# A scan-based FHN recurrence: three sweeps with p by triangular products, and the residual in one bank

## The chip, the cores and the metric

One Trainium2 chip, 8 cores; each core runs the same program on one of 8 batch rows, and no data pass between cores. The metric is the device time of the slowest core, in microseconds (us).

## What is computed

For a batch row, x has T = 128 steps of N = 256 features and cond is one row of 256. With q = p = cond at the start, each step takes one classical Runge-Kutta step (DT = 0.01) of

```
dq = q - q ** 3 / 3.0 - p + drive + tanh(q) @ coupling.T + bias
dp = EPSILON * (q + ALPHA - BETA * p)
x = x + attn(trace of q)            # layernorm, causal attention with one head, o_proj, residual
x = x + ffn(cond2_attn(x, cond))    # attention over features with head 1 of 16, then a SwiGLU of 1024
```

with the row of x as drive, EPSILON = 0.08, ALPHA = 0.7, BETA = 0.8.

## The kernel before

Features lie on partitions, in two chunks of 128; time lies along the free axis, so an array of all states is 128 x 2 x 128, written 128x256. Nothing loops over the 128 steps. The recurrence is solved as a whole: a guess (an exponential decay of cond, line 667) is improved by **sweeps**. A sweep linearizes the step around the present q: ScalarE makes tanh (cth, L592), squares (csq, L591) and the growth factor of each step (cgrow, L594); VectorE the products of neighbours (cprod, L671) and the cubic (ccub, L688); TensorE adds up in a bank of PSUM minus p, the coupling times tanh (L820), the drive and the cubic (L793, where a scaled unit matrix `diag` is the weight); VectorE scales the sum (cadd, L708) and runs the linear recurrence of q as two scans, one for each chunk (qc, L711). p follows from q by two more scans (cpi, L704) of the sums of neighbours (csum, on GpSimd, L491), and an f16 copy (cp16, on ScalarE, L602) feeds TensorE. There are 4 sweeps (COARSE); three "miss" terms made in sweeps 2 to 4 (L690, L694, L699, L715, and GpSimd's) correct the last one.

Behind the sweeps the exact **Runge-Kutta residual** of the q found is computed in four dependent stages. Each has tanh and square on ScalarE (L623, L624), th_lo, u, base, q_st and gain on VectorE (L729 to L742), and products on TensorE in a bank of its own (L793, L798, in two f16 parts of coupling and drive, hi and lo). acc (L746 to L755) and resid_q (L758) collect them. The **correction** is a scan of the residual (dq0, L764), its effect on tanh and p (d_th L767, p_change L771, a scan dp16 L775, bank 7, resid_q2 L778) and a second scan (dq1, L782). TensorE turns q + dq1 into tokens by rows (L888, L892).

The **tail** is the layernorm (stats, L381), both attentions and the SwiGLU. GpSimd compares dq1, the change from dq0 to dq1, q and p with bounds (L559 to L573); TensorE and ScalarE count (L897, L636), and VectorE makes a flag (unsettled, L788). Only if it is raised, 128 plain Runge-Kutta steps and the tail follow. Products of weights that need no data (`fold`) are put where TensorE waits, and `keep_warm` runs products of unit matrices that nobody reads.

Each engine has one list of instructions, in the order in which its block is written (SyncE L448, GpSimd L470, ScalarE L576, VectorE L638, TensorE L790); semaphores join them. SyncE issues the input transfers.

## Time and profile before

| what | value |
|---|---|
| median of 3 runs | 70.62 us (70.59 to 70.70) |
| the profiled execution | 71.06 us |
| span of its slowest core (of 68.0 to 69.5) | 69.5 us |
| VectorE busy | 43.9 us, 63% |
| TensorE busy (products) | 48.1 us, 69% |
| ScalarE busy | 24.5 us, 35% |
| GpSimd busy | 35.9 us, 52% |

The span runs from the first to the last instruction of one core; the execution's time has what lies around it as well. Busy shares are averages over stages in which different engines are waited for, so the rows further down are read by stage: PE is TensorE, DVE VectorE, ACT ScalarE, POOL GpSimd, SP SyncE, and L588 is line 588.

### The profile page before, as it was taken

Reading aid. Unit: us, or ns where it says so; the run is one execution under the profiler, and the core shown is the slowest. Engines: PE = TensorE matmul, PEld = TensorE weight load, DVE = VectorE, ACT = ScalarE, POOL = GpSimd, SP = SyncE. Lnnn points to the kernel's source line nnn. Section 1 sums busy time; section 2 is a strip of 40 time slices with the busy share of each in tenths; the row PEclk is TensorE's granted clock in tenths of the full one; section 3 lists DMA queues with packets and bytes.
Section 4 is the critical chain, followed back from the end, with each engine's and each line's share of the span. In section 5 each row is a group of like instructions: output and inputs, shape, how many; then the busy total and the mean of one; then the engine's idle time right before and its main releaser. Section 6 shows DMA issues by size and latency. Waiting matters only on the chain.

```text
span 69.5 us, 1001 instructions; the slowest of 8 cores (68.0 to 69.5 us)
## 1 busy us (share of the span) xinstructions
PE 48.1 (69%) x322; PEld 30.4 (44%) x322; DVE 43.9 (63%) x117; ACT 24.5 (35%) x65; POOL 35.9 (52%) x69
## 2 busy tenths in 40 slices
PE   0193398959254999659596798689697989798000
...
PEclk9999999999985556999999999999999999999996
...
DMA packets 2487, 5.15 MB, mean 74 GB/s; under 512 B 928, under 2 KB 1584, under 8 KB 2224
## 3 DMA queue, kind: packets, MB, share of 16 engines
...
q8 instruction: 3, 0.05, 0.3%
q14 instruction: 4, 0.03, 0.2%
...
## 4 chain that ended last, share of the span: by engine, by line
DVE 42%; PE 25%; issue 9%; ACT 8%; DMA 7%; SPq 2%; DVEq 0%; ACTq 0%
DMA xf<-in_x_feat 7%; DVE qc L711 6%; PE psum L336 5%; DVE cpi L704 4%; DVE u L733 4%; DVE base L737 3%; PE psum L310 3%; DVE cadd L708 2%; DVE ccub L688 2%; PE psum L245 2%; DVE q_st L740 2%; ACT th L623 2%; PE psum L260 2%; DVE th_lo L729 2%; PE psum L793 2%
## 5 line engine op out<-in xcount | busy, mean ns | idle before, releaser
L245 PE MATMUL psum<-diag 128*128 128x512 f16 x38 | 12.2, 412 | 3.2 <-POOL diag L479 3.2
L245 PEld LDWEIGHTS psum<-diag 128*128 128x128 f16 x38 | 4.0, 109 | 5.3 <-POOL diag L479 3.2
L437 POOL TENSOR_TENSOR resid<-xt,qtok 128x256 f32<-128x256 f32 x1 | 0.7, 722 | 9.1 <-ACT qtok L349 9.1
L820 PE MATMUL psum<-cth,c 128*128 128x128 f16 x32 | 4.1, 276 | 1.7 <-ACT cth L592 1.5
L570 POOL TENSOR_SCALAR ok_of<-acc 128x256 f32<-128x256 f32 x4 | 4.3, 1080 | 0.3
L711 DVE TENSOR_TENSOR_SCAN qc<-cgrow,cond_u,cadd 128x128 f32<-128x128 f32 x8 | 4.2, 567 | 0.1
L491 POOL TENSOR_TENSOR csum<-qc 128x256 f32<-128x256 f32 x4 | 3.0, 752 | 2.4 <-DVE qc L711 2.4
L602 ACT ACTIVATE cp<-cpi 128x258 f16<-128x258 f32 x3 | 1.3, 417 | 8.2 <-DVE cpi L704 8.2
L820 PEld LDWEIGHTS psum<-cth,c 128*128 128x128 f16 x32 | 2.6, 121 | 3.5 <-ACT cth L592 3.3
L336 PE MATMUL psum<-w_dn,u 128*128 128x256 f32 x16 | 3.7, 384 | 0.4 <-DVE u L430 0.4
L704 DVE TENSOR_TENSOR_SCAN cpi<-next_p,cond_p,csum 128x128 f32<-128x128 f32 x6 | 3.6, 640 | 0.0
L798 PE MATMUL psum<-th_lo,c_hi 128*128 128x128 f16 x16 | 1.8, 245 | 2.3 <-DVE th_lo L729 2.3
L336 PEld LDWEIGHTS psum<-w_dn,u 128*128 128x128 f32 x16 | 3.0, 190 | 1.0 <-issue 0.6
L479 POOL TENSOR_SCALAR diag<-ident 128x128 f16<-128x128 f32 x9 | 3.1, 364 | 0.4
L623 ACT ACTIVATE th<-q_st 128x256 f32<-128x256 f32 x3 | 1.3, 417 | 5.3 <-DVE q_st L740 5.3
L592 ACT ACTIVATE cth<-qc 128x129 f16<-128x129 f32 x8 | 2.4, 304 | 1.8 <-DVE qc L711 1.6
L793 PE MATMUL psum<-cp,diag 128*128 128x256 f16 x8 | 2.0, 344 | 1.5 <-ACT cp L602 1.5
L688 DVE TENSOR_TENSOR ccub<-csq,qc 128x258 f16<-128x258 f32 x4 | 2.9, 725 | 0.1
L793 PE MATMUL psum<-drive,diag 128*128 128x256 f16 x4 | 1.5, 376 | 1.8 <-DVE drive L682 1.8
L804 PE MATMUL psum<-wkt,wqt 128*128 128x256 f32 x8 | 2.7, 472 | 0.0
L798 PEld LDWEIGHTS psum<-th_lo,c_hi 128*128 128x128 f16 x16 | 1.1, 108 | 3.3 <-DVE th_lo L729 3.3
L793 PE MATMUL psum<-ccub,diag 128*128 128x256 f16 x8 | 2.3, 381 | 0.4 <-DVE ccub L688 0.4
...
## 6 DMA issues: line engine op xcount, KB each, us to landing
...
```

Of the source, the lines that this page charges most:

```text
L245: mm(psum[:, to, :], diag[:, PLUS, :], diag[:, 0:BANK // P, :], start=True, stop=True)
L336: last = mm(psum[:, Y_BANK, 0:N], hid[:, at, :], w_dn[:, at, :], start=(n == 0 and j == 0), stop=(n == len(GATED_OF) - 1 and j == HALF // ...
L479: nc.gpsimd.tensor_scalar(diag[:, i, :], ident[:, :], times, 0.0, ALU.mult, ALU.add).then_inc(s["diags"], 1)
L491: nc.gpsimd.tensor_tensor(csum[:, r, :, :], qc[:, r, :, 0:T], qc[:, r, :, 1:T + 1], ALU.add).then_inc(s["csum_done"], 1)
L570: nc.gpsimd.tensor_scalar(ok_of[:, i, :], ok_sq[:, i, :], most * most, 1.0, ALU.is_le, ALU.mult).then_inc(s["ok_done"], 1)
L688: nc.vector.tensor_tensor(ccub[:, r % 2, :, :], csq[:, r % 2, :, :], qc[:, r, :, :], ALU.mult).then_inc(s["ccub_done"], 1)
L704: scan(cpi[:, r, c, 1:T + 1], next_p[:, :], csum[:, r, c, :], cond_p[:, c:c + 1], ALU.mult, ALU.add).then_inc(s["cpi_done"], 1)
L711: scan(qc[:, r + 1, c, 1:T + 1], cgrow[:, r % 2, c, :], cadd[:, r % 2, c, :], cond_u[:, c:c + 1], ALU.mult, ALU.add).then_inc(s["cq_done"], 1)
L733: stt(out=u[:, i, :, :], in0=sq[:, i, :, :], scalar=HALF_H * TIMES[i], in1=q_st[:, i - 1, :, :] if i else q_from, op0=ALU.subtract, op1=AL ...
L793: return mm(psum[:, to, 0:N], diag[:, which, :], moving, start=start, stop=stop)
L798: last = mm(psum[:, to, m * P:(m + 1) * P], part[:, k, m * P:(m + 1) * P], moving[:, k, :], start=False, stop=stop and m == NC - 1 and k = ...
L820: mm(psum[:, r % 2, m * P:(m + 1) * P], c_16[:, k, m * P:(m + 1) * P], cth[:, r, k, at:T + at], start=False, stop=False)
```

## The change

Three sweeps instead of four, and no miss terms. p is no longer found by scans: TensorE turns q into time by rows (qt, f16) and multiplies it with a triangular matrix m1 that holds the whole recurrence of p. VectorE builds m1 by scans over a unit matrix in the setup; GpSimd builds further ones (mc, m3, alpha). The first qc are f16. Each sweep pushes the q of the sweep before; sweep 1 that of the guess.

The residual is written in closed form with one set of nonlinear functions: the growth w of a step (wh, from bank 5 and swing, which needs the gap between neighbours, bank 6), and one bank (4) that takes drive and coupling in two parts, th_lo, m3 and open_w. Sums of neighbours of q stand in bank 1, q by tokens in bank 3. VectorE joins them (curb, comb, resid_16). The correction is built in bank 6, out of the residual, bent_w, d_th, the push of dq0 and d_bent. One transfer (small, 128 x 16) replaces those of cond, bias, gamma, beta and a weight. The weight products of the second attention are moved into the attention, ScalarE's table load for the logarithm to a place ahead of dq_sq, and the checks to ScalarE at the end, as sums of squares in each partition.

**VectorE, the second sweep, before** (cprod to the first scan of q; cpi are the scans of p):

```order
L671 TENSOR_TENSOR cprod<-qc 128x256 [waits cq_done]
L688 TENSOR_TENSOR ccub<-csq,qc 128x258 [waits csq_done]
L704 SCALAR_TENSOR_TENSOR cpi<-next_p,cond_p,csum 128x128 [waits starts_done,csum_done]
L704 SCALAR_TENSOR_TENSOR cpi<-next_p,cond_p,csum 128x128
L708 SCALAR_TENSOR_TENSOR cadd<-cgrow,psum 128x256 [waits cps_done,cgrow_done]
L711 SCALAR_TENSOR_TENSOR qc<-cgrow,cond_u,cadd 128x128 [waits cadd_done]
```

and now:

```order
L672 TENSOR_TENSOR cprod<-qc1 128x256 [waits cq_done]
L698 TENSOR_TENSOR ccub<-csq,qc1 128x258 [waits csq_done]
L705 TENSOR_SCALAR c_third<-c_16 128x512
L713 SCALAR_TENSOR_TENSOR cadd<-cgrow,psum 128x256 [waits cps_done,cgrow_done]
L718 SCALAR_TENSOR_TENSOR qc2<-cgrow,cond_u,cadd 128x128 [waits cadd_done]
```

Between ccub and cadd the two scans of p are gone; a scaling of the coupling stands there in this sweep alone.

**VectorE, the first of the four stages of the residual, before:**

```order
L729 TENSOR_TENSOR th_lo<-th,cth 128x256 [waits th_done]
L733 SCALAR_TENSOR_TENSOR u<-sq,q_at 128x256 [waits sq_done,q_ready]
L737 TENSOR_TENSOR base<-q_at,u 128x256 [waits u_done]
L740 SCALAR_TENSOR_TENSOR q_st<-psum,base 128x256 [waits ps_done,base_done]
L742 SCALAR_TENSOR_TENSOR gain<-psum,u 128x256
```

and now the whole residual, up to the first scan of the correction:

```order
L723 SCALAR_TENSOR_TENSOR wh<-swing,psum 128x256 [waits turned_psum,swing_done]
L726 TENSOR_TENSOR th_lo<-th,cth 128x258 [waits th_done]
L728 TENSOR_TENSOR both_sq<-sq 128x256 [waits sq_done]
L731 TENSOR_TENSOR open_w<-open_at,wh 128x256 [waits open_at_done,wh_done]
L734 SCALAR_TENSOR_TENSOR curb<-both_sq,psum 128x256 [waits sum_psum,both_sq_done]
L738 SCALAR_TENSOR_TENSOR comb<-curb,less 128x256 [waits less_done,curb_done]
L742 SCALAR_TENSOR_TENSOR resid_16<-psum,comb 128x256 [waits fine_psum,comb_done]
L747 SCALAR_TENSOR_TENSOR dq0<-grow,resid_16 128x128 [waits grow_done,resid_done]
```

The four rounds of th_lo, u, base, q_st, gain became one list that waits for TensorE at four places (turned_psum, sum_psum, fine_psum, and q's own scans by way of ScalarE).

**TensorE, the third sweep, before** (ahead of it a fold; L793 adds by a unit matrix):

```order
L804 MATMUL psum<-wkt,wqt 128x256 [waits attn_in]
L804 MATMUL psum<-wkt,wqt 128x256
L245 MATMUL psum<-diag 128x512
L793 MATMUL psum<-cp16,diag 128x256 [waits cp16_done]
L793 MATMUL psum<-cp16,diag 128x256
L820 MATMUL psum<-cth,c_16 128x128 [waits cth_done]
L820 MATMUL psum<-cth,c_16 128x128 x3
L820 MATMUL psum<-cth,c_16 128x128 [waits cth_done]
L820 MATMUL psum<-cth,c_16 128x128 x3
L793 MATMUL psum<-drive_16,diag 128x256
L793 MATMUL psum<-miss,diag 128x256 [waits miss_done]
L793 MATMUL psum<-ccub,diag 128x256 [waits ccub_done]
```

and now:

```order
L787 MATMUL psum<-wkt,wqt 128x256 [waits attn_in]
L787 MATMUL psum<-wkt,wqt 128x256
L781 MATMUL psum<-m1,qt 128x128 [waits qt_done,cadd_done]
L781 MATMUL psum<-m1,qt 128x128
L771 MATMUL psum<-d_hi,diag 128x256
L818 MATMUL psum<-qc2,ident 128x128 [waits id_done,cq_done]
L819 MATMUL psum<-qc2,id_neg 128x128
L775 MATMUL psum<-cth,c_16 128x128 [waits cth_done]
L775 MATMUL psum<-cth,c_16 128x128 x3
L818 MATMUL psum<-qc2,ident 128x128 [waits cq_done]
L819 MATMUL psum<-qc2,id_neg 128x128
L775 MATMUL psum<-cth,c_16 128x128 [waits cth_done]
```

The minus p of two products is now a push of m1 and stands ahead of the wait for q; the two pairs of f32 products that make the gap (L818, L819) stand ahead of the products with tanh.

The core of the diff:

```diff
-COARSE = 4
...
+SWEEPS = 3
...
-SETTLED = 2.0 ** -9
-TURNED = 2.0 ** -10.5
+SETTLED = 2.0 ** -4
+TURNED = 2.0 ** -7.5
...
-            sp.dma_start(cf[:, :], cond_feat).then_inc(s["cond_in"], 16)
+            sp.dma_start(small[:, :], small_in).then_inc(s["cond_in"], 16)
             sp.dma_start(ct[:, :, :], coupling_t).then_inc(s["ct_in"], 16)
-            sp.dma_start(bias_sb[:, :], bias).then_inc(s["bias_in"], 16)
             sp.dma_start(xf[:, :, :], x_feat).then_inc(s["xf_in"], 16)
             for dst, src in ((wqt, wq_t), (wkt, wk_t), (wvt, wv_t), (wo_sb, wo)):
                 sp.dma_start(dst[:, :, :], src).then_inc(s["attn_in"], 16)
...
-                nc.gpsimd.tensor_tensor(csum[:, r, :, :], qc[:, r, :, 0:T], qc[:, r, :, 1:T + 1], ALU.add).then_inc(s["csum_done"], 1)
...
             nc.gpsimd.tensor_tensor(c_lo[:, :, :], c_u[:, :, :], c_hi[:, :, :], ALU.subtract).then_inc(s["c_lo_done"], 1)
...
+            nc.gpsimd.tensor_tensor(drive_u[:, :, :], drive_x[:, :, :], still[:, :, :], ALU.add).then_inc(s["drive_u_done"], 1)
...
+            nc.gpsimd.tensor_tensor(d_lo[:, :, :], drive_u[:, :, :], d_hi[:, :, :], ALU.subtract).then_inc(s["d_lo_done"], 1)
...
+            nc.gpsimd.tensor_tensor(bent_t[:, :, :], bent_d[:, :, :], cth[:, SWEEPS - 1, :, 0:T], ALU.mult).then_inc(s["bent_done"], 1)
...
+            nc.gpsimd.tensor_tensor(less[:, :, :], q_end[:, :, 0:T], q_end[:, :, 1:T + 1], ALU.subtract).then_inc(s["less_done"], 1)
...
+            nc.gpsimd.tensor_tensor(bent[:, :, :], bent_t[:, :, :], wh[:, :, :], ALU.add).then_inc(s["bent_done"], 1)
...
+            nc.gpsimd.tensor_tensor(bent_w[:, :, :], bent[:, :, :], edge[:, :, :], ALU.mult).then_inc(s["bent_w_done"], 1)
...
-                    act.wait_ge(s["cpi_done"], NC * (r + 1))
-                    nc.scalar.activation(cp16[:, r + 1, :, :], cpi[:, r, :, :], ACT.Copy, scale=DT * DT * EPS_P / 8.0).then_inc(s["cp16_done"], 1)
...
+                if r < 2:
+                    act.wait_ge(s["qt_psum"], r + 1)
+                    nc.scalar.activation(qt[:, r, :], psum[:, 3, 0:N], ACT.Copy, scale=1.0 / UNIT).then_inc(s["qt_done"], 1)
+                if r == 0:
+                    act.wait_ge(s["c_16_done"], 1)
+                    nc.scalar.activation(c_neg[:, :, :], c_16[:, :, :], ACT.Copy, scale=-1.0).then_inc(s["c_neg_done"], 1)
...
+            for c in range(NC):
+                act.wait_ge(s["cq_done"], NC * SWEEPS + c + 1)
+                nc.scalar.activation(th[:, c, :], q_end[:, c, :], ACT.Tanh, scale=1.0 / UNIT).then_inc(s["th_done"], 1)
+                nc.scalar.activation(sq[:, c, :], q_end[:, c, :], ACT.Square, scale=1.0 / UNIT).then_inc(s["sq_done"], 1)
+            act.wait_ge(s["q_tok_psum"], 1)
+            nc.scalar.activation(q_tok[:, :], psum[:, 3, 0:N], ACT.Copy).then_inc(s["q_tok_done"], 1)
...
+            act.wait_ge(s["both_sq_done"], 1)
+            nc.scalar.activation(grow[:, :, :], both_sq[:, :, :], ACT.Exp, bias=step_bias[:, :], scale=-HALF_H).then_inc(s["grow_done"], 1)
+            nc.scalar.preload_act_table_set("natural_log_exp_and_others")
+            act.wait_ge(s["dq0_done"], NC)
+            nc.scalar.activation(dq_sq[:, :, :], dq0[:, :, 0:T], ACT.Square,
+                                 scale=(2.0 ** 10 * UNIT / 2.0 * DT) ** 0.5 / UNIT / UNIT ** 0.5).then_inc(s["dq_sq_done"], 1)
+            act.wait_ge(s["dqt_psum"], 1)
+            nc.scalar.activation(dqt[:, :], psum[:, 3, 0:N], ACT.Copy, scale=-1.0 / UNIT).then_inc(s["dqt_done"], 1)
...
+            checks = ((dq1[:, :, 1:T + 1], 1.0 / (SETTLED * UNIT)), (dq_turn[:, :, :], 1.0 / (TURNED * UNIT)),
+                      (sq[:, :, :], 1.0 / INSIDE ** 2), (swing[:, :, :], DT / (CURVED * UNIT ** 3)))
+            for i, (of, scale) in enumerate(checks):
+                nc.scalar.activation(ok_sq[:, i, :, 0:of.shape[-1]], of, ACT.Square, scale=scale,
+                                     accum_out=ok_sum[:, i:i + 1]).then_inc(s["ok_sums"], 1)
...
+            scan(np_row[:, :], next_p[:, :], first[:, :], 0.0, ALU.mult, ALU.add).then_inc(s["np_done"], 1)
+            dve.wait_ge(s["kept_done"], 1)
+            scan(kept[:, :], next_p[:, :], id_kept[:, :], 0.0, ALU.mult, ALU.add).then_inc(s["kept_done"], 1)
...
+            stt(out=at_n[:, :], in0=ident[:, :], scalar=TO_Q - CARRIED, in1=kept[:, :], op0=ALU.mult, op1=ALU.add).then_inc(s["at_n_done"], 1)
...
+            nc.vector.tensor_tensor(at_both[:, 0:T], at_n[:, 0:T], at_n[:, 1:T + 1], ALU.add).then_inc(s["at_n_done"], 1)
+            dve.wait_ge(s["at_n_done"], 2)
+            nc.vector.tensor_scalar(m1[:, :], at_both[:, 0:T], -COUPLE, None, ALU.mult).then_inc(s["m1_done"], 1)
...
+            stt(out=d_hi[:, :, :], in0=xf[:, :, :], scalar=DRIVE, in1=still[:, :, :], op0=ALU.mult, op1=ALU.add).then_inc(s["d_hi_done"], 1)
...
-                    scan(cpi[:, r, c, 1:T + 1], next_p[:, :], csum[:, r, c, :], cond_p[:, c:c + 1], ALU.mult,
-                         ALU.add).then_inc(s["cpi_done"], 1)
...
+                    stt(out=swing[:, :, :], in0=cprod[:, r % 2, :, :], scalar=-UNIT * UNIT, in1=bank(6), op0=ALU.add,
+                        op1=ALU.mult).then_inc(s["swing_done"], 1)
...
+            stt(out=wh[:, :, :], in0=swing[:, :, :], scalar=W_UNIT * HALF_H / (UNIT ** 3), in1=bank(5), op0=ALU.mult,
+                op1=ALU.add).then_inc(s["wh_done"], 1)
...
+            dve.wait_ge(s["wh_done"], 1)
+            dve.wait_ge(s["open_at_done"], 1)
+            nc.vector.tensor_tensor(open_w[:, :, :], open_at[:, :, :], wh[:, :, :], ALU.mult).then_inc(s["open_w_done"], 1)
...
+            stt(out=curb[:, :, :], in0=both_sq[:, :, :], scalar=2.0 * SUM_TO - 6.0, in1=bank(1), op0=ALU.add,
+                op1=ALU.mult).then_inc(s["curb_done"], 1)
...
+            stt(out=comb[:, :, :], in0=curb[:, :, :], scalar=-DT / 12.0, in1=less[:, :, :], op0=ALU.mult,
+                op1=ALU.add).then_inc(s["comb_done"], 1)
...
+            stt(out=resid_16[:, :, :], in0=bank(4), scalar=HALF_H, in1=comb[:, :, :], op0=ALU.mult,
...
+                scan(dq0[:, c, 1:T + 1], grow[:, c, :], resid_16[:, c, :], 0.0, ALU.mult, ALU.add).then_inc(s["dq0_done"], 1)
...
+            nc.vector.tensor_tensor(d_th[:, :, :], edge[:, :, :], dq0[:, :, 0:T], ALU.mult).then_inc(s["d_th_done"], 1)
+            dve.wait_ge(s["dq_sq_done"], 1)
+            nc.vector.tensor_tensor(d_bent[:, :, :], dq_sq[:, :, :], q_end[:, :, 0:T], ALU.mult).then_inc(s["d_bent_done"], 1)
+            dve.wait_ge(s["turn_psum"], 1)
+            stt(out=add1[:, :, :], in0=grow[:, :, :], scalar=1.0, in1=bank(6), op0=ALU.add, op1=ALU.mult).then_inc(s["add1_done"], 1)
...
+                scan(dq1[:, c, 1:T + 1], grow[:, c, :], add1[:, c, :], 0.0, ALU.mult, ALU.add).then_inc(s["dq1_done"], 1)
...
+            for c in range(NC):
+                pe.wait_ge(s["cq_done"], c + 1)
+                last = mm(psum[:, 3, c * P:(c + 1) * P], qc[0][:, c, 0:T], diag[:, PLUS, :], start=(c == 0), stop=(c == NC - 1))
+            last.then_inc(s["qt_psum"], 1)
...
+            for r in range(SWEEPS):
+                to, now = r % 2, qc[r]
+                if r == 2:
+                    pe.wait_ge(s["cadd_done"], 1)
...
+                pe.wait_ge(s["qt_done"], max(r, 1))
+                pushed(to, m1, qt[:, max(r - 1, 0), :], start=True)
+                if r:
+                    add(to, PLUS, d_hi[:, :, :])
...
+                        mm(psum[:, 6, k * P:(k + 1) * P], ident[:, 0:P], now[:, k, 1:T + 1], start=(k == 0), stop=False)
+                        last = mm(psum[:, 6, k * P:(k + 1) * P], id_neg[:, :], now[:, k, 0:T], start=False, stop=(k == NC - 1))
...
+                    for at in range(2):
+                        products(to, c_16, k, cth[:, r, k, at:T + at])
...
+                if r == 1:
+                    pe.wait_ge(s["attn_in"], 16 * 4)
+                    fold(7, 0, wqt, wkt)
...
+            add(5, PLUS, alpha[:, None, :].to_broadcast([P, NC, T]), start=True)
+            for k in range(NC):
+                products(5, c_16, k, th2[:, k, 0:T])
+                products(5, c_neg, k, th2[:, k, 1:T + 1])
+            pe.wait_ge(s["mc_done"], 7)
+            pushed(5, mc, qt[:, 1, :], stop=True).then_inc(s["turned_psum"], 1)
             pe.wait_ge(s["d_lo_done"], 1)
+            add(4, FINE_DRIVE, d_hi[:, :, :], start=True)
+            add(4, FINE_DRIVE, d_lo[:, :, :])
...
+                for at in range(2):
+                    products(4, c_hi, k, th2[:, k, at:T + at])
+                    products(4, c_lo, k, th2[:, k, at:T + at])
...
+                pe.wait_ge(s["cq_done"], NC * SWEEPS + c + 1)
+                for at in range(2):
+                    last = mm(psum[:, 1, c * P:(c + 1) * P], ident[:, 0:P], q_end[:, c, at:T + at], start=(c == 0 and at == 0),
...
+                mm(psum[:, 3, c * P:(c + 1) * P], q_end[:, c, 0:T], ident[:, 0:P], start=(c == 0), stop=False)
...
+                last = mm(psum[:, 3, c * P:(c + 1) * P], wh[:, c, :], diag[:, THIRD, :], start=False, stop=(c == NC - 1))
...
+            for k in range(NC):
+                for at in range(2):
+                    products(4, c_hi, k, th_lo[:, k, at:T + at])
...
+            pushed(4, m3, q_tok)
+            pe.wait_ge(s["open_w_done"], 1)
+            add(4, TWO_THIRDS, open_w[:, :, :], stop=True).then_inc(s["fine_psum"], 1)
...
+            add(6, MINUS_HALF, resid_16[:, :, :], start=True)
...
+            for k in range(NC):
+                products(6, c_third, k, bent_w[:, k, :])
+            for c in range(NC):
+                pe.wait_ge(s["dq0_done"], c + 1)
+                last = mm(psum[:, 3, c * P:(c + 1) * P], dq0[:, c, 0:T], diag[:, PLUS, :], start=(c == 0), stop=(c == NC - 1))
...
+            for k in range(NC):
+                products(6, c_16, k, d_th[:, k, :])
+            pe.wait_ge(s["dqt_done"], 1)
+            pushed(6, m1, dqt)
+            pe.wait_ge(s["d_bent_done"], 1)
+            add(6, BENT, d_bent[:, :, :], stop=True).then_inc(s["turn_psum"], 1)
...
+                last = mm(psum[:, 3, c * P:(c + 1) * P], dq1[:, c, 1:T + 1], id_under[:, :], start=False, stop=(c == NC - 1))
```

## Rows read from the trace of the kernel before

**Rows 1.** The view of the cores: the slowest one's span and mean granted clock.

```profile
core 3: 69.5 us, clock 0.942
```

**Rows 2.** The page, the chain that ended last: its shares by engine.

```profile
DVE 42%; PE 25%; issue 9%; ACT 8%; DMA 7%; SPq 2%; DVEq 0%; ACTq 0%
```

**Rows 3.** That chain in order of time: start (us), length (us), what.

```profile
2.12 4.82 DMA xf<-in_x_feat
...
9.73 0.87 DVE qc L711 x2
...
13.38 1.64 DVE qc L711 x2
...
19.08 0.86 DVE qc L711 x2
...
23.77 0.87 DVE qc L711 x2
...
36.71 0.44 DVE resid_q L758
...
41.74 0.44 DVE stats L381
...
64.48 0.14 DVE unsettled L788
```

**Rows 4.** Timeline, setup and GpSimd: start, length, engine, line, operation, out<-in, shape.

```profile
3.17 0.58 DVE L667 TENSOR_SCALAR qc<-guess,cond_u 128x129 f32<-128x129 f32 x2
...
4.13 0.52 DVE L675 TENSOR_SCALAR c<-ct 128x512 f16<-128x512 f32 x1
...
13.94 0.78 POOL L514 TENSOR_TENSOR d_lo<-drive,d_hi 128x256 f16<-128x256 f32 x1
```

**Rows 5.** Timeline, third sweep, ScalarE and VectorE.

```profile
15.04 0.42 ACT L591 ACTIVATE csq<-qc 128x258 f32<-128x258 f32 x1 [0.43 <-DVE qc L711]
15.04 0.42 DVE L671 TENSOR_TENSOR cprod<-qc 128x256 f32<-128x256 f32 x1
...
15.49 0.73 DVE L688 TENSOR_TENSOR ccub<-csq,qc 128x258 f16<-128x258 f32 x1
...
18.65 0.39 DVE L708 SCALAR_TENSOR_TENSOR cadd<-cgrow,psum 128x256 f32<-128x256 f32 x1
```

**Rows 6.** TensorE: busy tenths and granted clock in 40 slices (the page), and its timeline.

```profile
PE   0193398959254999659596798689697989798000
...
PEclk9999999999985556999999999999999999999996
...
8.49 0.61 PE L793 MATMUL psum<-ccub,diag 128*128 128x256 f16 x2 [0.36 <-DVE ccub L688]
...
15.71 0.40 PE L820 MATMUL psum<-cth,c 128*128 128x128 f16 x4 [0.65 <-ACT cth L592]
...
16.27 0.39 PE L793 MATMUL psum<-ccub,diag 128*128 128x256 f16 x2
16.50 1.03 PE L804 MATMUL psum<-wkt,wqt 128*128 128x256 f32 x4
...
24.70 0.63 PE L798 MATMUL psum<-mid_th,c_hi 128*128 128x128 f16 x4
...
39.66 0.66 PE L888 MATMUL psum<-ident,q_at 128*128 128x128 f32 x4
```

**Rows 7.** Timeline, tail, ScalarE and VectorE.

```profile
52.96 0.51 ACT L366 ACTIVATE sq<-sq,nmax 128x256 f32<-128x256 f32 x1 [1.42 <-DVE nmax L416]
...
58.75 1.27 ACT L377 ACTIVATE th<-psum 128x256 f32<-128x256 f32 x4 [1.15 <-PE psum L318]
...
63.46 0.42 DVE L433 TENSOR_TENSOR y<-psum,x 128x256 f32<-128x256 f32 x1 [2.88 <-PE psum L336]
```

**Rows 8.** Timeline, ScalarE, the start of the program.

```profile
0.74 1.28 ACT L578 ACT_TABLE_LOAD   x1 [0.74 <-PEq L1049]
...
2.48 0.20 ACT L580 ACTIVATE decay<-cf 128x2 f32<-128x2 f32 x1 [0.45 <-DMA cf<-in_cond_feat]
```

More of the change, by code:

```diff
@@ L161, in fhn_attention_ffn @@
[L161 to L165 removed]
+        swing, open_at = sb("swing", [P, NC, T]), sb("open_at", [P, NC, T])
+        wh, open_w = sb("wh", [P, NC, T], F16), sb("open_w", [P, NC, T], F16)
```

688 lines of the change are left out of this document (307 added, 381 removed).

## The prediction

> **What bounds the kernel now.** I read first the view of the cores: the slowest has a span of 69.5 us at a mean granted clock of 0.942 [rows 1]. The profiled execution took 71.06 us, so 1.56 us lie around its span, and it is 0.44 us above the median of 70.62; the sum below is made against 71.06 and 0.44 is taken off at the end. Second, the shares of the chain that ended last: VectorE has 42% of it, TensorE 25%, ScalarE 8%, transfers 7% [rows 2]. Third, that chain in order of time, which cuts the span into parts [rows 3]: x lands at 2.12 + 4.82 = 6.94; the scans that end the four sweeps end at 10.60, 15.02, 19.94 and 24.64; the residual is complete at 36.71 + 0.44 = 37.15; the first instruction behind the recurrence (stats, the layernorm's) starts at 41.74; the flag is made at 64.48. So the sweeps take 24.64, residual and correction 41.74 - 24.64 = 17.10, and the rest 69.5 - 41.74 = 27.76. VectorE and TensorE wait for each other by turns in the first two parts; no transfer is late after x. The change rewrites these two parts and leaves the third nearly alone.
>
> **Sweep 1.** Its guess needs the condition row alone: two operations of 0.58 together from 3.17 [rows 4], so q stands at 3.75. The change puts two more scans, a scaling and a sum ahead of it and takes a reduction, a copy and a 258-wide scaling away: I take 0.4 later, 4.15. Then VectorE's list is the bound: cprod 0.45 (0.42 in [rows 5]), two 128-wide operations for m1 0.55, four of 2 elements 0.3, still 0.5 (the pair in [rows 4] had 0.58), c_16 0.5 (0.52 in [rows 4]), d_hi 0.5, ccub 0.7 (0.73 in [rows 5]), in sum 3.5: 7.65. x is issued one place earlier, which only makes it come before d_hi wants it (6.94 now); if it does not, d_hi starts at 6.94 and ccub ends at 8.2. Behind that two adds on TensorE, 0.61 as at 8.49 [rows 6], cadd 0.39 [rows 5] and two scans 0.87 [rows 3]: 9.5, with a gap 9.6; with x late 10.2. p needs no scans here (they were between ccub and cadd).
>
> **Sweeps 2 and 3.** Sweep 2: cprod 0.42 and ccub 0.73 [rows 5], adds 0.61 [rows 6], cadd 0.39, scans 0.87, and 0.2 of gaps: 3.2, where sweep 2 now takes 15.02 - 10.60 = 4.42. The p scans, the sum on GpSimd and the f16 copy that stood in that loop are gone; TensorE's push of the turned q uses the previous sweep's, so it waits for nothing. In sweep 3 TensorE's own list is longer: the fold 1.03, the two pushes and d_hi about 0.4, two gap pairs in f32 at 0.33 each (half of the 0.66 for the turn at 39.66), two groups of products at 0.40, the adds 0.39 [rows 6], in sum 3.3. About 1.3 of it passes under the cadd and scans of sweep 2; 2.0 is left, then cadd 0.4 with gaps and scans 0.87: 3.4. The last scan ends at T = 9.6 + 3.2 + 3.4 = 16.2, instead of 24.64. The fourth sweep and the miss terms (4.70) are the larger half of that.
>
> **Residual and correction.** Everything that needs only sweep 2's tanh is put ahead of T. Two adds of 256 columns start at 16.27 and the next instruction at 16.50: 512 columns per 0.23 [rows 6]. Bank 5 (1536 columns) and bank 4's known part (2560) take 1.84; TensorE begins them when the adds end, at T - 1.3, and is through at T + 0.55, if GpSimd has d_lo by then (its own list ends, by durations such as 0.78 for a two-input operation [rows 4], near 15.5 to 16, about when bank 4 wants it; if it is late, up to +1.0). Six f32 products of 128 columns at 0.27 to 0.33 (half of 0.66 for two, first pipelined): 1.7, T + 2.25. Turn of wh 0.3, the copy of q by tokens on ScalarE 0.42 (0.42 for the same size at 15.04 [rows 5]): T + 3.0. The f32 push of m3 0.5, the add of open_w 0.27, resid_16 0.44 [rows 3]: T + 4.25. th_lo, both_sq, curb and comb, five VectorE operations of 0.4 to 0.45 with wh, lie beside this. dq0's scans 0.87: T + 5.1. dq_sq and the copy dqt on ScalarE, 0.42 each: T + 5.95; push and the add of d_bent 0.45, add1 0.44, scans 0.87, the f32 turn into tokens 0.66 [rows 6]: T + 8.3. Now this part takes 17.10; it gives back 8.8, because three of four stage round trips and the separate p scan are gone.
>
> **The tail.** Two small f32 products move into the attention (0.15) and the flag gets a longer path (a compare, a reduction, a one-column product: 0.1). Four check squares on ScalarE replace GpSimd's work: each 0.51 to 0.6 [rows 7], from the end of the silus at 58.75 + 1.27 = 60.02, so done at 62.4, before y starts at 63.46 [rows 7]. Without that cover they would cost up to 2.4. Cost: 0.25.
>
> **Contention.** GpSimd's d_lo (13.94, 0.78) runs inside the pair of scans at 13.38, which took 1.64 where the others took 0.86 or 0.87 [rows 3, 4]: the scans were longer by the whole of it. After the change c_lo, drive_u and d_lo stand in the sweeps, and bent, bent_w near dq0's scans. Below it could cost nothing, if they all meet PSUM reads; above three such, 2.3. I take one, 0.8, as one of four scan pairs was hit before. The Trainium skill, "SBUF — State Buffer", on the engine ports, says that an operation with two SBUF inputs on VectorE and one on GpSimd exclude each other for the whole instruction. By that every meeting costs its length, and the sum would be 1.5 worse; the row agrees for its one meeting.
>
> **Sum.** 24.64 - 16.2 = 8.4 from the sweeps, 8.8 from the residual, less 0.8 and 0.25: 16.2. 71.06 - 16.2 = 54.9 for such an execution, 54.4 for the median.
>
> **Rivals.**
> 1. *TensorE falls to its lower level.* In slices of 69.5 / 40 = 1.74 us the granted clock was 5 to 6 tenths from 20.9 to 27.8 (nearer 1.2 than 2.4 GHz), and TensorE had been busy 2 tenths of the slice from 17.4 to 19.1 [rows 6]. Four products took 0.63 at 24.70 and 0.40 at 15.71: 1.57 times. The new sweep 3 has 3.3 of TensorE's work and the residual about 6 on or near the path; all at the low level +5, if it lasts as long as here (6.9 of the 11.7 us from the end of sweep 2) +2.9: 57.3. For it: f32 products now wait for VectorE and ScalarE. Against: TensorE has work through T.
> 2. *GpSimd meets every scan pair*: three meetings instead of one, 2 × 0.78: 55.9. For it: its list has three two-input operations between 12 and 16. Against: cadd reads PSUM and was not lengthened.
> 3. *The ACT table is in the way.* Its load (1.28 at the start of the program [rows 8]) now stands between grow and dq_sq. grow ends near T + 3.6, so the load is over by T + 4.9 and dq0's scans by T + 5.1: hidden. If ScalarE stays shut for the same length again, dq_sq starts 1.1 later: 55.5. Against: decay started at 2.48, 0.46 behind the end of the first load (0.74 + 1.28 = 2.02), and waited for its data to the last [rows 8]. The Trainium skill, "ScalarE: Activation LUTs", section "What ACT_TABLE_LOAD costs", gives 1283 ns for the load and some 1380 ns for a drain; the first agrees with the row, the second no row shows; by it an estimate is 55.7.
> 4. *Slower: the flag is raised.* The checks are now sums of 256 squares in each of 128 partitions, and a single sum over 1 sends the kernel through 128 plain steps of four stages; at eight dependent VectorE operations a stage and 0.14 for the smallest [rows 3], 570 us more, so about 620. It decides when the third sweep leaves a bend or change a few times larger than before: three sweeps rather than four with the miss terms speak for it, the closed form's second correction against it. No row bears on it.
> 5. *It gains more*: no contention, x early: 53.3.
>
> **How the numbers follow.** Forecast 0.60 (its own range 53.2 to 55.4), rival 1 0.14, rival 2 0.12, rival 3 0.05, rival 4 0.03, rival 5 0.05, and 0.01 that all terms cancel. Predicted: 54.4 us. Range 52.6 to 57.4: the lower end has 0.7 below rival 5 for the bounds of f32 products and the setup, the upper end takes in rival 1 at its likeliest size; left out are rival 4 and the long forms of rival 1. A difference of 0.2% is what a measurement of this kernel can tell from none. Faster 0.96, same 0.01, slower 0.03.
>
> **What would show it.** In the profile after: the scans of sweep 1 end at 9.6 (not 10.2), T is at 16.2 to 17, resid_16 ends 4.25 behind T, stats starts at T + 8.3, and the rest is 28.0 long. TensorE's clock is not at 5 tenths after 13 us (rival 1); scan pairs of 1.6 count the meetings (rival 2); dq_sq follows dq0 by under 0.2 (rival 3). The prediction is wrong if T is later than 18, or the residual longer than 10, with none of these at work.

## The result, and the profile after

The changed kernel takes 53.48 us (median of 4 runs, 52.81 to 53.49), the kernel before 70.66 beside it on the same chip (4 runs, 70.59 to 71.18). The ratio is 0.7534 with a 95% interval of 0.7465 to 0.7602: faster. The profiled execution took 53.49.

First the cores, as in [rows 1]: span and mean granted clock.

```profile
core 1: 51.4 us, clock 1.000
...
core 3: 49.7 us, clock 1.000
...
core 5: 51.7 us, clock 0.934
```

Core 5 is the slowest, cores 3 and 7 are the fastest. They run the same program, 2.0 apart. The page's shares of the chain (to [rows 2]) and its granted clock in 40 slices (to [rows 6]), for core 5:

```profile
PEclk9999999655557999999999999999999999999999
...
PE 49%; DVE 22%; DMA 10%; ACT 7%; issue 6%; SPq 2%; DVEq 0%
```

TensorE now has 49% of the chain, where it had 25%, and VectorE 22%, where it had 42%. A slice is 1.29 us; the clock stands at 5 tenths from 10.3 to 15.5. That chain in order of time, core 5 (start, length, what; to [rows 3]):

```profile
1.65 4.98 DMA xf<-in_x_feat
...
6.66 0.67 DVE d_hi L693
...
8.88 0.50 DVE qc L718
...
17.33 0.88 DVE qc L718
...
22.07 0.44 DVE resid L742
...
27.06 0.44 DVE stats L423
...
50.23 0.15 DVE unsettled L766
```

x lands at 6.63, 0.3 earlier than before, and d_hi waits for it. The chain leaves each scan pair where another engine takes over; VectorE's timeline on the same core (start, length, line, operation, out<-in) has the second and the last pair whole:

```profile
12.41 1.71 DVE L718 TENSOR_TENSOR_SCAN qc<-cgrow,cond_u,cadd 128x128 f32<-128x128 f32 x2
...
17.33 1.24 DVE L718 TENSOR_TENSOR_SCAN qc<-cgrow,cond_u,cadd 128x128 f32<-128x128 f32 x2
```

The last scan pair begins at 17.33 and ends at 18.57 (T), stats begins at 27.06, and the flag stands at 50.38, where it stood at 64.62. The same timeline on core 3 (in brackets the idle time before it and what ended it):

```profile
8.39 1.01 DVE L718 TENSOR_TENSOR_SCAN qc<-cgrow,cond_u,cadd 128x128 f16<-128x128 f32 x2
...
11.86 0.86 DVE L718 TENSOR_TENSOR_SCAN qc<-cgrow,cond_u,cadd 128x128 f32<-128x128 f32 x2
12.75 1.20 DVE L672 TENSOR_TENSOR cprod<-qc 128x256 f32<-128x256 f32 x1
...
15.50 1.33 DVE L718 TENSOR_TENSOR_SCAN qc<-cgrow,cond_u,cadd 128x128 f32<-128x128 f32 x2
...
20.08 0.42 DVE L742 SCALAR_TENSOR_TENSOR resid<-psum,comb 128x256 f16<-128x256 f32 x1 [0.34 <-PE psum L771]
20.54 0.74 DVE L747 TENSOR_TENSOR_SCAN dq<-grow,resid 128x128 f16<-128x128 f32 x2
...
25.13 0.43 DVE L423 BATCH_NORM_STATS2 stats<-psum 128x6 f32<-128x256 f32 x1 [1.31 <-PE psum L908]
```

Core 3's scans end at 9.40, 12.72 and 16.83, and stats begins 8.30 behind the last. In parts, all in us (before is core 3 of [rows 1, 3]; the forecast has its 0.8 for contention in the sweeps and its 0.25 in the tail):

| part | before | forecast | after, core 5 | after, core 3 |
|---|---|---|---|---|
| start to T | 24.64 | 17.0 | 18.57 | 16.83 |
| T to stats | 17.10 | 8.3 | 8.49 | 8.30 |
| stats to the flag's end | 22.88 | 23.13 | 23.32 | 23.32 |
| flag's end to the end of the span | 4.88 | 4.88 | 1.3 | 1.3 |
| around the span | 1.56 | 1.56 | 1.8 | |
| sum | 71.06 | 54.87 | 53.49 | |

Two lines miss. The sweeps end 1.6 later than forecast on the slowest core (not on core 3), and the end of the program is 3.6 shorter, which nothing in the forecast provided for. The experiments are about these two.

### The profile page after: what moved, and what is told of

The parts are those of the page before. It is cut to its first block, busy times and chain, and to the rows that moved or that the text cites. A ratio compares the mean times of both kernels' runs of the same rounds, so it can differ in the third digit from the quotient of the medians.

```text
span 51.7 us, 908 instructions; the slowest of 8 cores (49.7 to 51.7 us)
## 1 busy us (share of the span) xinstructions
PE 41.0 (79%) x300; PEld 28.7 (56%) x300; DVE 31.0 (60%) x95; ACT 23.7 (46%) x69; POOL 17.4 (34%) x43
## 4 chain that ended last, share of the span: by engine, by line
PE 49%; DVE 22%; DMA 10%; ACT 7%; issue 6%; SPq 2%; DVEq 0%
DMA xf<-in_x_feat 10%; PE psum L369 7%; PE psum L787 5%; PE psum L775 4%; PE psum L338 4%; PE psum L258 3%; DVE qc L718 3%; PE psum L771 2%; PE psum L274 2%; PE psum L818 2%; DVE comb L738 2%; PE psum L322 2%; PE psum L284 2%; DVE cadd L713 2%; PE psum L819 2%
## 5 line engine op out<-in xcount | busy, mean ns | idle before, releaser
L258 PE MATMUL psum<-diag 128*128 128x512 f16 x26 | 9.3, 426 | 3.3 <-POOL diag L517 3.3
L593 ACT ACTIVATE csq<-qc 128x129 f32<-128x129 f16 (+1 forms) x6 | 1.9, 310 | 5.1 <-DVE qc L718 4.7
L718 DVE TENSOR_TENSOR_SCAN qc<-cgrow,cond_u,cadd 128x128 f32<-128x128 f32 (+1 forms) x6 | 4.1, 727 | 0.1
L369 PE MATMUL psum<-w_dn,hid 128*128 128x256 f32 x16 | 3.7, 384 | 0.4 <-DVE hid L475 0.4
L369 PEld LDWEIGHTS psum<-w_dn,hid 128*128 128x128 f32 x16 | 3.0, 190 | 1.0 <-issue 0.6
L338 PE MATMUL psum<-w_gu,head 128*32 128x256 f32 x32 | 1.9, 381 | 0.2 <-DVE head L465 0.2
L787 PEld LDWEIGHTS psum<-wkt,wqt 128*128 128x128 f32 x8 | 1.9, 264 | 0.3
L787 PE MATMUL psum<-wo_sb,wvt 128*128 128x256 f32 x8 | 2.1, 380 | 0.0
L672 DVE TENSOR_TENSOR cprod<-qc 128x256 f32<-128x256 f16 (+1 forms) x3 | 1.9, 626 | 0.1
L595 ACT ACTIVATE cth<-qc 128x129 f16<-128x129 f16 (+1 forms) x6 | 1.8, 297 | 0.0
```

Source lines behind the costliest of these rows:

```text
L258: mm(psum[:, to, :], diag[:, PLUS, :], diag[:, 0:BANK // P, :], start=True, stop=True)
L338: last = mm(psum[i * TILE:(i + 1) * TILE, WEIGHED_BANK[half], 0:HALF], head[:, k, :], w_gu[:, k, at:at + HALF], start=(k == 0), stop=(k == ...
L369: last = mm(psum[:, Y_BANK, 0:N], hid[:, at, :], w_dn[:, at, :], start=(n == 0 and j == 0), stop=(n == len(GATED_OF) - 1 and j == HALF // ...
L593: nc.scalar.activation(csq[:, r % 2, c, :], qc[r][:, c, 0:T + 1], ACT.Square, scale=(DT / 6.0) ** 0.5 / UNIT).then_inc(s["csq_done"], 1)
L595: nc.scalar.activation(cth[:, r, c, :], qc[r][:, c, 0:T + 1], ACT.Tanh, scale=1.0 / UNIT).then_inc(s["cth_done"], 1)
L672: nc.vector.tensor_tensor(cprod[:, r % 2, :, :], qc[r][:, :, 0:T], qc[r][:, :, 1:T + 1], ALU.mult).then_inc(s["cprod_done"], 1)
```

## The experiments

**The end of the program.** Behind the flag stands the branch over the 128 plain steps. Busy times leave branches out, but the view by source line has them (line, engine, operation, length in ns as min/median/max, first and last start in us; PEldq is TensorE's sequencer). TensorE's branch, first before (core 3), then after (core 5):

```profile
L1007 PEldq COMPARE_BRANCH  x1: 3897/3897/3897, 65.6 to 65.6; - x1
```

```profile
L1023 PEldq COMPARE_BRANCH  x1: 358/358/358, 51.3 to 51.3; - x1
```

It takes 3.40 to 3.96 on the eight cores before and 0.36 on all of them after; the other engines' branches take 0.05 or 0.07 in both. Before, its end is the end of the span, and 3.90 - 0.36 = 3.54 is the 3.6 that the end became shorter. What makes it long is the question. The transfers between the flag's end and the end of the span, first before (66.5 to 67.5, core 3), then after (50.7 to 51.7, core 5), last after, behind the span (51.7 to 53.5); queue, kind, packets, MB, share:

```profile
q8 instruction: 1, 0.02, 9.2%
q14 instruction: 1, 0.01, 3.1%
```

```profile
q1 hardware_dynamic: 103, 0.09, 26.2%
```

```profile
q8 instruction: 1, 0.02, 3.2%
q14 instruction: 2, 0.02, 2.1%
```

Before, with the output already landed at 65.6, two packets of instructions are fetched in the span; after, there is the output alone in the span, but three packets of the same queues follow 0.8 to 1.0 behind it, 2.1 to 2.3 behind the flag (2.0 to 2.1 before). So the packets do not tell the two kernels apart; the length of the branch does. Theory: the branch jumps over the plain steps to a target that is not at hand and has to be fetched; the change shortens TensorE's code (322 executed matmuls before, 300 after), so that the target is at hand. The rival is that the end follows the output's transfer or something else that the change moved. Three kernels test it.

*pe_pad* adds 40 matmuls to TensorE's code behind the branch, which is never run:

```diff
             tail_pe(pe, s, [0] * len(WARM_TAIL), again=True)
+            keep_warm(5, 40)
```

> Dead code only: 40 products (80 or more instructions of TensorE) are added to the fallback, which is jumped over. Theory A (the 3.5 us that the end of the program lost belong to the code that the last branch jumps over, here TensorE's: its target has to be fetched or not): the stretch from the flag to the end of the span grows from 1.3 us towards the 4.9 us of before, the time from 53.5 to about 57. Theory B (the end became shorter for another reason, the flag's path or the output's): no change, 53.5 within 0.5.

It took 56.58 (56.18 to 57.03; ratio 0.7926, 0.7882 to 0.7971), 3.1 more than after. Its slowest core, the end of its chain, TensorE's branch, and its transfers from 51.5 to 52.5:

```profile
core 7: 54.9 us, clock 0.980
```

```profile
49.87 0.15 DVE unsettled L766
```

```profile
L1024 PEldq COMPARE_BRANCH  x1: 3997/3997/3997, 50.9 to 50.9; - x1
```

```profile
q8 instruction: 1, 0.02, 9.4%
q14 instruction: 2, 0.02, 5.6%
```

The flag is as early as in after (50.02), and 4.9 pass to the end of the span instead of 1.3. TensorE's branch is at its long form again, 4.00; the three packets come 1.9 to 2.1 behind the flag, about where after has them, and lie inside the span because the branch now lasts beyond them; a fourth comes 1.1 behind the span. Code that is never executed costs 3.1 in time, 3.6 in the stretch.

*before_no_fallback* and *after_no_fallback* leave out the branch and the 128 plain steps behind it; the flag is still made:

```diff
-        flag = nc.values_load(unsettled[0:1, 0:1], min_val=0, max_val=1)
-        with nc.If(flag > 0):
...
```

> The kernel before without its fallback: the flag is made, but neither read nor branched on (left out: reading the flag, the branch, the plain steps). Theory A (the jump over the fallback costs 3.5 us in the kernel before): 70.6 - 3.5 to 4 = 66.6 to 67.1, and the span ends when the output has landed, about 1.3 us behind the flag. Theory B (no cost in the jump): 70.0 to 70.6.

> The changed kernel without its fallback (left out: reading the flag, the branch, the plain steps). Theory A: the jump costs the changed kernel next to nothing, as the output's landing ends the span anyway: 53.0 to 53.5. Theory B (reading a flag and branching costs the same in both kernels): it gains as much as the kernel before gains without its fallback.

The kernel before drops to 67.06 (ratio 0.9434, 0.9393 to 0.9476), by 4.1; its chain's end and its slowest core's span:

```profile
64.57 0.14 DVE unsettled L788
```

```profile
core 3: 65.8 us, clock 0.948
```

The flag is where it was [rows 3], and 1.1 pass to the end, not 4.9. The kernel after drops by 0.5 only, to 53.00 (ratio 0.7463, 0.7425 to 0.7502; its interval overlaps that of after). Without the branch on either side the change is worth 67.06 - 53.00 = 14.1, with it 17.2: 3.1 of the gain are the jump's (3.5 by the ratios, each to its own kernel before). The Trainium skill, "Runtime: NRT & Kernel Launch", section "Instruction fetch mechanics", says that a taken branch to a target outside the pages at hand has to wait until its page is fetched; the branch's 0.36 and 4.00, with nothing but dead code between the two kernels, agree. That it is a fetch that the branch waits for is not shown, as the packets come in after too. That code added to TensorE's list behind the branch makes the branch long, and that the long branch is what ends the span late, is shown.

*dve_pad* puts 120 small fills into VectorE's code behind the branch instead:

```diff
+                    for _ in range(120):
+                        nc.vector.memset(step_sum_q[:, 0, :], 0.0)
```

> 120 dead instructions of VectorE in the fallback. Theory A in the form that only TensorE's code matters: 53.5 within 0.5, flag to end 1.3 us. In the form that any engine's code that is jumped over matters (VectorE's fallback is 214 instructions then, TensorE's is longer even without a pad): 56 to 57, flag to end 4.5 us.

It took 55.97 (55.62 to 56.73; ratio 0.7893, 0.7858 to 0.7927). So VectorE's code has its price too, 2.5. But the longest span is 51.3 and the flag-to-end distance that of after: in the profiled execution (55.65) 4.3 lie around the span, where there were 1.8 (4.1 to 4.9 in the other executions). TensorE's branch takes 0.35 there and VectorE's own 0.07, as in after, and a fourth packet of instructions comes 3.4 behind the last recorded instruction. The form of the theory that only TensorE's code counts has fallen. Why the one price shows inside the span, in the branch, and the other behind it was not tried.

**The size of a sweep.** *four_sweeps* has SWEEPS = 4, *four_sweeps_nf* the same without branch and plain steps:

```diff
-SWEEPS = 3
+SWEEPS = 4
...
```

> The changed kernel with four sweeps instead of three, the rest as it is (one more push, products, cubic and scans). By the prediction's terms a middle sweep is 3.2 us (on a core whose TensorE is at its upper level; measured on such a core 3.5): 53.5 + 3.2 to 3.9 = 56.7 to 57.4. Rival (the sweep's price is set by TensorE's lower level, 0.6 for four products and 1.9 for the fold): up to 4.5, so 58.0. The first would split the gain of 17 us: about 4 for the sweep left out, the rest for the residual and the shorter sweeps.

> Four sweeps in the changed kernel, and no fallback in either, so that no code is jumped over: against the changed kernel without its fallback (53.0). Theory A says that 3.3 of the 8.1 us of the fourth sweep were the jump, so one sweep costs 4.3 to 4.9: 57.3 to 57.9. If the sweep itself cost 8: 61.

They took 61.56 (ratio 0.8664, 0.8621 to 0.8707), above both expectations, and 57.55 (0.8113, 0.8071 to 0.8155). Against 53.48 a sweep seems to cost 8.1; against each other without the branch it is 57.55 - 53.00 = 4.55, nearly the 4.70 that the fourth sweep of before took. The other 3.5 are again the jump: on core 0 the flag of four_sweeps ends at 52.89 and the span at 57.3, and TensorE's branch takes 3.50. That sweep stands ahead of the branch: it is not only what is jumped over that counts. Whether it is how much code of TensorE's there is in all, or where in it the branch falls, was not tried. warm, below, with 306 executed matmuls for after's 300, keeps the short branch (0.36); four_sweeps has 313.

**Why the sweeps end late on most cores.** TensorE's timeline of after, core 3, then core 1 (the same two groups):

```profile
9.48 0.40 PE L775 MATMUL psum<-cth,c 128*128 128x128 f16 x4 [0.32 <-ACT cth L595]
...
11.13 1.03 PE L787 MATMUL psum<-wkt,wqt 128*128 128x256 f32 x4
```

```profile
10.46 0.61 PE L775 MATMUL psum<-cth,c 128*128 128x128 f16 x4 [0.26 <-ACT cth L595]
...
11.98 1.91 PE L787 MATMUL psum<-wkt,wqt 128*128 128x256 f32 x4
```

0.61 against 0.40 is 1.53 times, near the 1.57 between the two levels of [rows 6], and 1.91 against 1.03 is 1.85 times: the lower level. Cores 1, 2, 4, 5 and 6 have such rows, with the fold at 1.82 to 1.91; cores 0, 3 and 7 don't. Core 0 has the lower level too, but only earlier: an idle product of 512 columns in sweep 1 takes 0.63 there (at 7.87) and 0.38 on cores 3 and 7. What else is long is seen beside GpSimd's list on core 3:

```profile
12.40 1.27 POOL L553 TENSOR_TENSOR c_lo<-c_u,c_hi 128x512 f16<-128x512 f32 x1
...
15.15 0.67 POOL L562 TENSOR_TENSOR d_lo<-drive_u,d_hi 128x256 f16<-128x256 f32 x1
15.78 0.77 POOL L566 TENSOR_TENSOR bent_t<-bent_d,cth 128x256 f32<-128x256 f32 x1
```

c_lo runs into cprod (1.20, where [rows 5] has 0.42), d_lo and bent_t into the third scan pair (1.33 for 0.86). On core 0, where c_lo starts with the second scan pair, that pair takes 1.93, and T is 17.77 with sweeps 2 and 3 at the upper level (sweep 1 ended 0.53 later than on core 3). Two causes, then: TensorE's level, and meetings with GpSimd. Theory C: taking the meetings away gives their length. Rival: the level sets T on the slow cores whatever GpSimd does.

*quiet_pool* fills c_lo and d_lo with zero; the low parts of coupling and drive are left out:

```diff
-            nc.gpsimd.tensor_tensor(c_lo[:, :, :], c_u[:, :, :], c_hi[:, :, :], ALU.subtract)...
+            nc.gpsimd.memset(c_lo[:, :, :], 0.0)...
...
+            nc.gpsimd.memset(d_lo[:, :, :], 0.0)...
```

> Leaves out GpSimd's c_lo, drive_x, drive_u and d_lo (c_lo and d_lo are set to zero, so the low parts of coupling and drive are missing from the residual). Theory C (contention: GpSimd's two-input operations lengthen VectorE's in sweeps 2 and 3; on a core with TensorE at its upper level c_lo lay in the 1.20 us cprod of sweep 3, where 0.42 is usual, and d_lo and bent_t in the 1.33 us pair of scans, where 0.86 is usual): cprod back to 0.42, the last pair near 0.9 to 1.1, the last scan 1.0 to 1.4 us earlier on such a core, the time 0.8 to 1.2 shorter: 52.3 to 52.7. Rival (TensorE's list sets the sweeps on the slowest cores, where it is at its lower level, so the cover holds): within 0.3, 53.2 to 53.6.

53.49 (52.7 to 53.67; ratio 0.7501, 0.7448 to 0.7553): no gain that shows. Its timeline on core 7, at the upper level, then on core 3, at the lower:

```profile
12.75 0.42 DVE L666 TENSOR_TENSOR cprod<-qc 128x256 f32<-128x256 f32 x1
...
13.88 0.42 DVE L703 SCALAR_TENSOR_TENSOR swing<-cprod,psum 128x256 f32<-128x256 f32 x1 [0.33 <-PE psum L813]
...
14.85 1.26 DVE L712 TENSOR_TENSOR_SCAN qc<-cgrow,cond_u,cadd 128x128 f32<-128x128 f32 x2
```

```profile
16.41 0.42 DVE L703 SCALAR_TENSOR_TENSOR swing<-cprod,psum 128x256 f32<-128x256 f32 x1 [1.86 <-PE psum L813]
```

On core 7 cprod is back at 0.42 and T at 16.11, 0.73 before that core's 16.84: the meetings were real. Not all are gone: the last pair still takes 1.26 rather than 0.86, and GpSimd's bent_t, which stays in, runs beside it (14.80 to 15.45). On core 3 VectorE is as quick, and then waits 1.86 for TensorE's gap products. The program ends with its slowest core, so the rival held.

*pool_order* makes c_u, c_hi and c_lo ahead of the matrices m3 and mc, in order to have c_lo done before the sweeps:

```diff
+            pool.wait_ge(s["ct_in"], 16)
+            nc.gpsimd.tensor_scalar(c_u[:, :, :], ct[:, :, :], UNIT, 0.0, ALU.mult, ALU.add)...
...
+            nc.gpsimd.tensor_tensor(c_lo[:, :, :], c_u[:, :, :], c_hi[:, :, :], ALU.subtract)...
```

> Only GpSimd's order: c_u, c_hi and c_lo go ahead of m3 and mc, so that c_lo falls in sweep 1, beside reads of PSUM and the setup. Theory C: the 1.20 us cprod of sweep 3 is gone, 0.5 to 0.8 us gained on cores at the upper level: 52.7 to 53.2 for the slowest core, unless ccub or the scans of sweep 1 take the hit instead (then 53.5). Rival (TensorE's lower level sets the slowest core): within 0.3.

A miss: 54.22 (53.81 to 54.74; ratio 0.766, 0.7612 to 0.7708), 0.7 more. VectorE and GpSimd, core 7:

```profile
7.17 1.37 DVE L695 SCALAR_TENSOR_TENSOR d_hi<-xf,still 128x256 f16<-128x256 f32 x1
...
7.05 1.20 POOL L532 TENSOR_TENSOR c_lo<-c_u,c_hi 128x512 f16<-128x512 f32 x1
```

c_lo now runs through d_hi (0.45 on core 3 of after), in sweep 1. The Trainium skill, "SBUF — State Buffer", section "SBUF: two separate sides", says that of a VectorE operation with two SBUF inputs and a GpSimd operation that reads SBUF the one that starts second waits for the whole instruction of the first; d_hi, which starts 0.12 behind c_lo and ends 0.29 behind it, agrees. So the same 1.2 us of GpSimd cost d_hi 0.9. How much of the 0.7 this is was not separated: on this core the third sweep also waits 0.91 for TensorE's gap products, where it did not in after.

*warm_fill_nf* (no branch, no plain steps) gives TensorE six products of ones from 1.1 us on and an idle product behind the pushes of sweeps 1 and 2. *warm* is the same idea in the whole changed kernel, with four products of a zeroed f16 tile:

```diff
+            pe.wait_ge(s["rows_done"], 1)
+            for _ in range(4):
+                mm(psum[:, 2, :], warm_16[:, 0:P], warm_16[:, :], start=True, stop=True)
...
+                if r < 2:
+                    keep_warm(2, 1)
```

> The changed kernel without its fallback (53.0), with TensorE kept busy more: six products of ones from 1.1 us on, and one product of unit matrices each behind the pushes of sweeps 1 and 2. Theory D (on the slowest cores the sweeps are 1.5 to 1.7 us longer because TensorE's products take 0.61 rather than 0.40, as after idle time in sweeps 1 and 2): more cores have the short products from 6 us on, the last scan of the slowest core is at 16.8 to 17.2 instead of 18.3 to 18.6, the time 0.8 to 1.5 shorter: 51.5 to 52.2. Rival (the level does not follow this idle time): 53.0, or up to 0.4 longer for the added products.

> The whole changed kernel with TensorE kept busy from 1.1 us on (four products of a zero tile ahead of the unit matrices, one each behind the pushes of sweeps 1 and 2): 12 TensorE instructions more. Theory D: the gain seen without the fallback (0.8) is had here too, 52.5 to 52.9, if the 12 instructions don't bring the jump's price back (theory A); if they do, 55.5 to 56.2 with a stretch of 4.5 us from the flag to the end.

52.17 (ratio 0.735, 0.7325 to 0.7375) against 53.00 without the products, and 52.42 for warm (52.38 to 52.48; ratio 0.7413, 0.7396 to 0.743) against 53.48: 0.8 and 1.06 for work that nobody reads. In warm all cores have spans of 50.5 or 50.6. Core 1 on TensorE, VectorE and GpSimd:

```profile
9.96 0.40 PE L777 MATMUL psum<-cth,c 128*128 128x128 f16 x4 [0.32 <-ACT cth L596]
...
12.19 1.93 DVE L720 TENSOR_TENSOR_SCAN qc<-cgrow,cond_u,cadd 128x128 f32<-128x128 f32 x2
...
16.76 1.12 DVE L720 TENSOR_TENSOR_SCAN qc<-cgrow,cond_u,cadd 128x128 f32<-128x128 f32 x2
...
12.20 1.15 POOL L554 TENSOR_TENSOR c_lo<-c_u,c_hi 128x512 f16<-128x512 f32 x1
```

The products are at 0.40, T is 17.88 on this core. But sweep 2 ends at 14.12, where core 5 of after has it too (12.41 + 1.71): the scans start 0.2 earlier, and c_lo, which starts with them, makes them 1.07 longer than 0.86. Of the 1.12 by which stats comes earlier here (25.94) than on core 5 of after, 0.69 is gained in sweep 3 and 0.43 behind T, where comb takes 0.42 and not 0.98: on core 5 of after GpSimd's bent_w (21.03, 0.72) runs beside it. The meetings that cost nothing in quiet_pool's comparison are the bound now. Which of the two additions holds the level was not separated.

*warm_quiet* joins warm's edit and quiet_pool's, the fourth of four cases:

> warm with GpSimd's c_lo and d_lo as fills with zero, as in quiet_pool; the low parts of the coupling and of the drive are left out. Theory D (two covers: TensorE at its lower level hides the meetings with GpSimd on most cores, and the meetings hide the gain of TensorE's higher level): with both taken away every core is like core 7 of quiet_pool. In warm the scans of sweep 1 end at 10.04, some 0.6 later than on that core, and T is 17.88; sweep 2 loses the 1.07 that its scan pair had over 0.86, sweep 3 0.3 to 0.6 of cprod and ccub: T 16.5 to 16.8 on every core, stats 24.6 to 24.9, spans 49.2 to 49.5, time 51.1 to 51.5, against 52.42 for warm and 53.49 for quiet_pool. Rival (one cause alone: the meetings cost nothing once TensorE is fast, since the shared tail waits elsewhere): 52.2 to 52.5. Rival 2 (less on GpSimd lets TensorE be fed later in some stretch and its level falls on some core): 53 and more on that core.

51.52 (51.49 to 52.11; ratio 0.7262, 0.7229 to 0.7295), every core at a span of 49.5. Core 1, VectorE:

```profile
12.19 0.86 DVE L714 TENSOR_TENSOR_SCAN qc<-cgrow,cond_u,cadd 128x128 f32<-128x128 f32 x2
...
15.18 1.26 DVE L714 TENSOR_TENSOR_SCAN qc<-cgrow,cond_u,cadd 128x128 f32<-128x128 f32 x2
...
24.91 0.43 DVE L424 BATCH_NORM_STATS2 stats<-psum 128x6 f32<-128x256 f32 x1 [1.31 <-PE psum L909]
```

T is 16.44. Without the low parts' work the ratio falls by 0.003 in after, inside the intervals, and by 0.015 in warm, 1.07 us of 71.05 (0.90 between the medians); the two together give 1.96, where alone they give 0 and 1.06. Each cause had covered the other. The meetings' 0.9 needs another place for that work, which was not found.

*warm_trim* takes six idle products out of warm again, two ahead of stats and four in the tail:

```diff
-WARM = [3, 2, 1, 2, 2, 3, 3]
-WARM_TAIL = [3, 1, 1, 1, 1, 1, 1, 3, 1, 1]
+WARM = [3, 2, 1, 2, 2, 1, 3]
+WARM_TAIL = [1, 1, 1, 1, 1, 1, 1, 1, 1, 1]
```

> The same with six idle products taken away elsewhere (two ahead of the turn into tokens, four in the tail), so that TensorE has as many instructions as the changed kernel. Theory A: the jump stays cheap, flag to end 1.3 us; theory D: 52.3 to 52.9. If the products that were taken away kept TensorE at its upper level in the tail, the attention's products are longer there and it is 53.5 or more.

Not conclusive: seven executions took 51.97 to 52.15 three times (ratio 0.7359, 0.7333 to 0.7384) and 53.53 to 53.84 four times (median of all 53.53). Two of the products ahead of stats stood on the path: stats begins at 25.52 on core 1, 25.94 in warm. In the longer executions one or two cores have spans of 51.7 or 51.8, the others 50.1. What made them long, and so whether the idle products of the tail are needed, is not shown.

**The best version** that computes all of the reference is warm, 52.42.

## Why the prediction came out as it did

Forecast 54.4, measured 53.48: faster as forecast and inside the range, but by two misses of opposite sign, which is luck: with the end as long as before (3.6 more) it would have been 57.1, close to rival 1's 57.3.

- *The end of the program* was the step that failed in kind: "the rest" was taken from the profile before as one block of 27.76, to which 0.25 was added. Inside it 4.88 lay between the flag and the end of the span [rows 1, 3], and that was not asked about: 3.90 of it was TensorE's branch. It belongs to the length of the code, not to the tail: 3.6 less after, and the rest, 28.0 in the forecast, was 24.6.
- *Sweep 1*: 9.6 forecast, 10.2 if x is late. d_hi starts 0.03 behind x on core 5, and the scans there end at 10.05; on core 3 they end at 9.40. Both forms of the term were seen, and a third that it lacked: on cores 1, 2, 4 and 6 they end at 10.56 to 10.74. There TensorE is at its lower level already (ccub's two adds 0.61, on core 3 0.39), cadd starts at 8.58 to 8.77 rather than 7.93, and the scan pair takes 1.52 rather than 1.01; how these hang together was not tried.
- *Sweeps 2 and 3*: 3.2 and 3.4 forecast, 3.32 and 4.11 on core 3, 4.07 and 4.45 on core 5. Where the level, c_lo and d_lo are out of the way, on core 7 of quiet_pool, T is 16.11 against the forecast's 16.2. Per instruction the working was close, with errors that cancel: in sweep 3 each gap pair took 0.55 and 0.50 (starts 12.40 to 12.95 and 13.18 to 13.68 on core 3 of after), not 0.33, as half of the turn's 0.66 is one product and a pair has two; the groups of products beside them took 0.23 and 0.22 in the row, not 0.40; and the last scan pair holds 0.40 of a meeting. Of the sums, 2.0 + 0.4 + 0.87 is 3.3 and not 3.4, T + 5.95 + 2.42 is T + 8.4 and not T + 8.3; the two cancel.
- *Rival 1*, the lower level, was the other failure: it was at work in sweeps 2 and 3 on five of the eight cores, beside the forecast case on the others, and not in its place. It lay from 10.3 to 15.5 on core 5, where the text said that the clock would not stand at 5 tenths after 13; the residual ran at the upper level. What holding the level gave back was 1.06 (warm), not 2.9. Setting it against the forecast as an alternative, with 0.14, was wrong: with eight cores the slowest decides, and it is enough if one falls.
- *Contention*: 0.8 for one meeting; 0.73 at T on core 7, 0.9 in time between warm and warm_quiet. The size was close, but it was made up of several meetings (cprod, the scan pairs, comb). That it would be hidden by TensorE was not foreseen.
- *Rival 2*, a meeting in every scan pair, was half there: the pairs took 1.17, 1.71 and 1.24 on core 5, 1.54 more than three of 0.86, and 1.01, 0.86 and 1.33 on core 3. quiet_pool shows that taking most of it away gave the program nothing while the level was low.
- *Residual and correction*: 8.3 forecast, 8.30 on core 3 and 8.49 on core 5. Inside, two terms were off against each other: resid is done at T + 3.7 rather than 4.25, and from there to stats it takes 4.6 rather than 4.05; up to 0.42 of that were idle products in front of the last turn (warm_trim). So the agreement of the sum is in part luck.
- *The tail* up to the flag: 23.32 for 23.13, so the edits cost 0.44, not 0.25.
- *Rival 3*, the table load. ScalarE, core 3 of after:

```profile
19.91 1.28 ACT L622 ACT_TABLE_LOAD   x1
...
21.32 0.42 ACT L624 ACTIVATE dq_sq<-dq 128x256 f32<-128x256 f16 x1
```

The load ends at 21.19, the scans at 21.28, and dq_sq starts at 21.32: hidden, and ScalarE is not shut for longer than the load. The extra 1.1 is refuted; of the Trainium skill's "ScalarE: Activation LUTs", section "What ACT_TABLE_LOAD costs", the load's 1283 ns agrees with 1.28, and the further drain of some 1380 ns does not appear in these rows, neither ahead of the load (grow ends at 19.89) nor behind it.
- *Rival 4*: nothing of the plain steps runs behind the flag in the profile; it was not raised.
- *Rival 5*, 53.3, is nearest to the measured number, but not for its reason: contention was there, and x was late on core 5.
